# Moving VectorE's copy of results behind two subtractions in a block of the expert stage

## The edit

In VectorE's step, the copy of y of block k-3, with its waits, now stands after `xT_lo` and `w_lo` of block k and ahead of the gated products of block k-1. The instructions themselves, and the other engines' programs, are the same.

```diff
                     def block_of(k, u):
-                        if live(k, 3):
-                            dve.wait_ge(y_done, k - 2)
-                            if live_prior(k, 5):
-                                dve.wait_ge(st[(u - 3) % 2], half(k - 5, u - 5))
-                            if isinstance(k, int) and k == 4:
-                                table_of_blocks(4)
-                            V.tensor_copy(ys[:, (u - 3) % 2, :, :].rearrange("p t c -> p (t c)"), banks[7][:, 0:2 * C]).then_inc(y_copied, 1)
                         if live(k, 0):
                             dve.wait_ge(hi_done, k + 1)
...
                             dve.wait_ge(w_hi_done, k + 1)
                             V.tensor_tensor(w_lo[:, u % 2, :], w_raw[:, u, :], w_hi[:, u % 2, :].bitcast(f32), ALU.subtract).then_inc(w_lo_done, 1)
+                        if live(k, 3):
+                            dve.wait_ge(y_done, k - 2)
+                            if live_prior(k, 5):
+                                dve.wait_ge(st[(u - 3) % 2], half(k - 5, u - 5))
+                            if isinstance(k, int) and k == 4:
+                                table_of_blocks(4)
+                            V.tensor_copy(ys[:, (u - 3) % 2, :, :].rearrange("p t c -> p (t c)"), banks[7][:, 0:2 * C]).then_inc(y_copied, 1)
                         if live(k, 1):
                             par = (u - 1) % 2
```

## What the kernel has to compute

```python
flat = _rmsnorm(x, ln2_w).reshape(-1, Cx)                     # 8192 tokens x 128
probs = jax.nn.softmax(flat @ router_w.T, axis=-1)
tp, ti = jax.lax.top_k(probs, TOPK)
...
for e in range(NE):                                            # 8 experts, hidden size 341
    hh = jax.nn.silu(flat @ w1[e].T) * (flat @ w3[e].T)
    out = out + weights[:, e:e + 1] * (hh @ w2[e].T)
return x + out.reshape(Bx, Tx, Cx)
```

## The kernel as it stood

| | before |
|---|---|
| time, median of 3 runs | 890.93 us (890.72 to 891.1) |
| the profiled execution | 889.38 us, span 887.5 us |
| TensorE matmul busy | 842.0 us, 95% of the span |
| VectorE busy | 727.6 us, 82% |
| ScalarE busy | 552.4 us, 62% |
| copies of y, line 1773 | 71, first at 286.3 us, last at 549.1 us |
| mean granted TensorE clock | 0.984 of full |

### Profiler output for the unedited kernel

The page is one execution under the profiler, slowest core; times in us unless marked ns, Lnnn a source line. Parts: engine busy times, 40 slices in busy tenths (PEclk is TensorE's granted clock), DMA queues, the critical chain, the costliest instruction groups (busy, mean ns, idle before and its releaser), DMA issues.

```text
span 887.5 us, 23631 instructions
## 1 busy us (share of the span) xinstructions
PE 842.0 (95%) x6722; PEld 676.0 (76%) x6723; DVE 727.6 (82%) x2864; ACT 552.4 (62%) x1167; POOL 434.5 (49%) x428
## 2 busy tenths in 40 slices
PE   8999999999856999999999998799999999999998
PEld 8788889888745999999999998455555555555553
DVE  5899999999846897777777877888888888888863
ACT  4798989989734566666666653455555555555564
POOL 3348888887767900320200022855556666666300
PEclk9999999999967999999999999999999999999999
DMA  4612121213115766666666651333334443433322
GB/s 124 183 31 74 57 68 56 71 56 107 45 35 160 224 178 165 180 178 170 168 175 163 182 139 37 116 114 118 114 114 123 136 142 129 131 119 113 101 84 95
DMA packets 102414, 105.95 MB, mean 119 GB/s; under 512 B 27102, under 2 KB 86384, under 8 KB 100176
## 3 DMA queue, kind: packets, MB, share of 16 engines
q1 hardware_dynamic: 91808, 86.36, 33.2%
q0 software_dynamic: 8880, 18.19, 6.5%
q10 hardware_dynamic: 1664, 0.66, 0.3%
HBM read 79.94 MB, written 25.23 MB: 118 GB/s over the span
## 4 chain that ended last, share of the span: by engine, by line
PE 38%; issue 14%; POOL 11%; DVE 4%; ACT 1%; DMA 1%; ACTq 0%; POOLq 0%; DVEq 0%; SPq 0%
PE banks L2216 15%; PE banks L2253 10%; POOL expert_rows L1538 8%; PE banks L2377 3%; PE banks L2369 2%; PE banks L2345 2%; PE banks L2228 2%; POOL rs_c L1556 1%; POOL xb_c L1548 1%; PE banks L2285 1%; DMA slots_out<-ys 1%; PE banks L2274 1%; ACT h L1622 1%; DVE w_lo L1790 0%; DVE base_all L1912 0%
## 5 line engine op out<-in xcount | busy, mean ns | idle before, releaser
L1538 POOL DMA_INDIRECT expert_rows<-slots_out,slot_c x128 | 147.0, 1149 | 88.3 <-DVE ys L1773 57.1
L371 POOL DMA_INDIRECT slots_in<-flat,slot_now x120 | 120.7, 1005 | 35.2 <-issue 34.5
L2216 PE MATMUL banks<-xT_hi,w_hi 128*128 128x256 f32 (+1 forms) x426 | 125.7, 295 | 0.6 <-DVE w_lo L1790 0.6
L2216 PE MATMUL banks<-xT_hi,w_lo 128*128 128x256 f32 (+1 forms) x426 | 119.7, 281 | 0.0
L2216 PE MATMUL banks<-xT_lo,w_hi 128*128 128x256 f32 (+1 forms) x426 | 119.3, 280 | 0.0
L2253 PE MATMUL banks<-w_sb,prod 128*128 (+1 forms) x852 | 107.0, 275 | 2.8 <-DVE ys L1773 2.8
L2253 PEld LDWEIGHTS banks<-w_sb,prod 128*128 128x128 f32 (+1 forms) x852 | 101.2, 191 | 3.3 <-issue 3.2
L2216 PEld LDWEIGHTS banks<-xT_hi,w_hi 128*128 128x128 f32 (+1 forms) x426 | 75.1, 176 | 1.1 <-issue 1.1
L2216 PEld LDWEIGHTS banks<-xT_lo,w_hi 128*128 128x128 f32 (+1 forms) x426 | 75.4, 177 | 0.0
L2216 PEld LDWEIGHTS banks<-xT_hi,w_lo 128*128 128x128 f32 (+1 forms) x426 | 75.2, 176 | 0.0
L2345 PE MATMUL banks<-f_hi,ew_hi 128*128 128x512 f32 x96 | 65.4, 681 | 9.2 <-ACT h L1622 8.9
(11 more groups left out here) (312 smaller groups left out, 2404.2 us busy)
## 6 DMA issues: line engine op xcount, KB each, us to landing
gate_bc<-gates_dram SPq DMA_DIRECT2D x16, 1536.0 KB
w_raw<-in_w SPq DMA_DIRECT2D x71, 342.0 KB, 3.4
xs<-slots_in SPq DMA_DIRECT2D x71, 128.0 KB, 2.7
slots_out<-ys SPq DMA_DIRECT2D x71, 128.0 KB, 3.2
base_all<-in_x SPq DMA_DIRECT2D x16, 256.0 KB, 3.1
out<-ob SPq DMA_DIRECT2D x16, 256.0 KB, 2.6
slots_in<-zrow SPq DMA_DIRECT2D x20, 128.0 KB, 3.0
adjt<-in_adj_t SPq DMA_DIRECT2D x32, 64.0 KB
```

The costliest lines, as they stand in the source:

```text
L371: G.indirect_dma_start(out=slots_in, out_offset=bass.IndirectOffsetOnAxis(ap=slot_now0[p][:, n:n + 1], axis=0), in_=flat[p][:, n // 2, :], ...
L1538: G.indirect_dma_start(out=rows[p][:, n, :], out_offset=None, in_=slots_out[0:filled(g) * R, :], in_offset=bass.IndirectOffsetOnAxis(ap=sl ...
L2216: last = T.matmul(banks[bank][0:m, half * R:(half + 1) * R], ww[:, par, n * HIDP + c * P:n * HIDP + c * P + m], xx[:, par, :], start=q == ...
```

## Expected

The prediction took TensorE to bound the kernel where the change acts: 68 steps x 0.47 = 32 us, plus 2 us for last steps and restart, so 890.9 + 34 = 925 us, with a range of 915 to 937 us.

## Timing with the edit

Run time went up by 4.4%.

| | before | after |
|---|---|---|
| time, median | 890.58 us (10 runs) | 929.66 us (10 runs) |
| ratio after / before | | 1.0445, 95% interval 1.0422 to 1.0469 |
| the profiled execution | 889.38 us, span 887.5 us | 931.9 us, span 930.1 us |
| up to the expert stage (its first product) | 279.6 us | 283.0 us |
| expert stage, to the end of the last copy of y | 269.9 us | 310.2 us |

The kernel became slower by 39.1 us, and the loss lies in the stage that was changed: 310.2 - 269.9 = 40.3 us in the two profiled executions, of which the rest gives 1.1 us back. (The last three rows are the spans cut at the first line 2216 row, which is the first hidden product, and at the end of the last copy. The spans differ by 42.6 us, more than the medians: 3.4 us lie ahead of the stage, in code that did not change, where the mean granted clock was 0.96 before and 0.94 after.

The account below looks back on a forecast made before the run.

Parts of the forecast that it names:

- TensorE bounds the stage before: From 400 to 450 us TensorE is busy for all 50.00 us at full clock, VectorE for 36.81 us.
- A slack of 1.5 us: Before the change, the copy of y ends at 421.07 and TensorE needs bank 7 only at 422.58.
- Other VectorE work can't move forward to make room: xT_lo waits for xT_hi, which waits for this step's transposes, and these stand behind the previous y on TensorE.
- The later gated products cost nothing: On VectorE the gated products come 0.42 us later, but they are needed a step later.
- The way to end not slower: y's weight loads are recorded before TensorE truly needs bank 7; time 891 us, chance of within 0.2% 0.04.
- the delay of 0.47 us per step: TensorE begins y at about 423.05, 0.47 us late, in each of 68 steps: 32 us.
- 2 us added for the last steps and the restart: 2 us for last steps with VectorE graph tiles ahead of the copy, and for TensorE's restart after a wait.
- 0.05 us from the signal between ScalarE and VectorE: Signal from copy's end to TensorE's y: some 0.05 us, as from xT_hi's end (421.23) to xT_lo's start (421.27).
- the forecast 4.16 us: Length of a step in the changed kernel, about 4.16 us for 3.69 us before.

## Afterwards

### Why the prediction was right, and where it was short

The main cause: the copy of y (the expert's results, 12 matmuls a step) releases the one bank, bank 7, into which TensorE writes the next y, and behind two subtractions the release comes after TensorE is ready. It recurs in every step (one step per block of 256 rows) because the previous y holds up the transposes from which those subtractions start. This is a ring: transposes, `xT_hi` on ScalarE, the subtractions `xT_lo` and `w_lo` on VectorE, copy, y, transposes. The step grew from 3.69 to 4.21 us, and the expert stage from 269.9 to 310.2 us. With the transposes moved ahead of the y behind which they stood on TensorE, and VectorE in the changed order, the kernel took 895.35 us, 1.0022 (0.9985 to 1.006) of the time before.

- TensorE bounds the stage before, at full clock, with VectorE at three quarters: right (50.00 and 36.81 us of 50). The slower stage kept the full clock, 1.00 from 400 to 450 us.
- A slack of 1.5 us between the copy and the next y, spent by the two subtractions: right. With the copy behind the first subtraction only, it ended 0.49 us ahead of y and the time was 890.8 us, ratio 0.9994; behind both, the time was 929.66 us.
- Other VectorE work can't move forward to make room: right. VectorE's wait for `xT_hi` rose from 16.8 to 97.9 us.
- The later gated products cost nothing: right, though they came 0.14 us later and not 0.42 us, since VectorE had waited there for ScalarE's SiLU before (it ended at 422.57, the product began at 422.60). Delayed alone, by an idle addition, to 2.88 us behind the transposes (2.73 us before, 2.87 us in the changed kernel), they left the time at 892.96 us, ratio 1.0018 (0.9985 to 1.0051).
- The way to end not slower, that y's weight loads are recorded before TensorE truly needs the bank: it did not happen. TensorE waited for the copy 68 times, where it had waited twice.
- The size was short: 34 us were forecast and 39.1 us came. The mis-sized term is the delay of 0.47 us per step, with 2 us added for the last steps and the restart. That term was also added up wrongly: from its own rows the copy ends at 422.54 + 0.42 = 422.96 and y begins at 423.01, 0.43 us late, which would have made 31 us instead of 34 us. So a slip in the sum hid a part of what the signal was under-priced by, and that the forecast came as near as it did is in part luck.

What was mis-sized can be read from the starts of `xT_hi` in each of the 71 blocks, 0 to 70, in both traces, counted from the first block. Blocks 16 to 59 are worked on in a loop of the program, four steps to a turn, 11 turns. The lag of the changed kernel grows by 8.1 us up to block 16, by 24.7 us over the 44 steps inside the loop, and by 6.4 us in the 10 steps behind it, in all 39.2 us. At 0.47 us a step it would have been 6.6 (14 steps), 20.7 and 4.7 us, and 2 us were added. So most of the shortfall arose in the loop.

First, the signal from a copy's end to TensorE's first weight load takes 0.24 us (copy to 438.87, y at 439.11), where the prediction took 0.05 us from the signal between ScalarE and VectorE, 0.19 us too little. This was partly offset: the copy starts 0.08 us before the recorded end of `w_lo` (437.67 + 0.86 = 438.53, copy at 438.45), and its start-to-start distances are 0.40 and 0.78 us. A plain step came to 4.21 us instead of the forecast 4.16 us (4.12 us, added up rightly). The Trainium skill ("Perfetto Trace Analysis", Per-engine timelines) says that the propagation of a semaphore behind an instruction's end stands in no record; the trace agrees in so far as those 0.24 us appear only as "issue". What they consist of was not tested.

Second, in the loop two of every four steps take 4.29 and 4.30 us instead of 4.21 us from `xT_hi` to `xT_hi` (starts 428.18, 432.46, 436.76, 440.97), 0.17 us in all: 11 turns, about 2 us. From y to y the same 0.17 us falls on one step. Their period is that of the loop's body. Before the change four steps took 14.76 us, exactly 4 x 3.69, because TensorE always had work waiting, and a late step (3.76 us) was made up by the next (3.62 us). That these are the engines' jumps back to the loop's start is read from the period, not tested.

Third, some of the last steps take VectorE's graph tiles (small pieces of the second layer's graph step, which stand among the last blocks) into the ring. From block 67 to 68 a step took 5.10 us for 4.12 us before, a loss of 0.98 us. The rows, first of the kernel before, then of the changed kernel:

```profile
526.39 0.47 ACT L1605 ACTIVATE xT_hi<-banks,ln 128x256 fp32r<-128x256 f32 x1 [1.18 <-PE banks L2228]
...
530.51 0.48 ACT L1605 ACTIVATE xT_hi<-banks,ln 128x256 fp32r<-128x256 f32 x1 [1.18 <-PE banks L2228]
```

```profile
566.19 0.47 ACT L1605 ACTIVATE xT_hi<-banks,ln 128x256 fp32r<-128x256 f32 x1 [2.15 <-PE banks L2228]
566.69 0.29 DVE L1777 COPY tT_c<-banks 128x128 f32<-128x128 f32 x1 [2.13 <-ACT xT_hi L1605]
566.90 0.34 DVE L1762 SCALAR_TENSOR_TENSOR base_all<-banks,deg,xb_c 128x128 f32<-128x128 f32 x1
567.16 0.47 DVE L1780 SCALAR_TENSOR_TENSOR xT_lo<-banks,ln,xT_hi 128x256 fp32r<-128x256 f32 x1
...
568.33 0.42 DVE L1790 COPY ys<-banks 128x256 f32<-128x256 f32 x1
...
571.29 0.47 ACT L1605 ACTIVATE xT_hi<-banks,ln 128x256 fp32r<-128x256 f32 x1 [2.17 <-PE banks L2228]
```

The two tiles push `xT_lo` 0.47 us back (566.69 to 567.16), and the copy with it. Such tiles were free while the copy stood ahead of them. Three steps lost 0.98 us each in this way and two more lost 0.7 and 0.8 us. One step gave 0.14 us back, since the kernel before had itself lost time there, at block 65 (5.10 us). The 2 us that the prediction added for the tiles and the restart were about right for the tiles and left nothing for the restart and the loop.

### What to carry to other kernels

An instruction that frees a buffer for the bounding engine has a deadline of its own, however idle its engine is: read the slack from its end to the next use, and move it only within that. Then ask whether what now stands ahead of it depends, through other engines, on the very work that waits for the release; if so, the delay beyond the slack is paid once per step. A ring can be cut on either side: the early copy did it on VectorE, and transposes ahead of y did it on TensorE (895.35 us). When a ring is priced, every link gets its measured handover, and each work placed ahead of the release is followed back to what it waits for itself. With the copy behind the gated products too, the kernel took 1007.45 us (one run), above the 985 to 1000 us expected, because those products wait for a SiLU that waits for the late TensorE.

### What the runs showed of the hardware

- A stopped TensorE started its weight load 0.24 us behind the end of VectorE's copy in the changed kernel (438.87 to 439.11) and as late with the copy last in the block (430.60 to 430.84). In a plain step `xT_lo` on VectorE started 0.04 us behind the end of `xT_hi` on ScalarE (437.23 to 437.27). The handover price taken from one pair of engines did not hold for the other.
- TensorE's busy time rose with the stalls, from 842.0 to 864.2 us, for the same 6722 matmuls: 19.3 of the 22.2 us are in the expert stage (265.8 to 285.1 us). The mean record of y's matmuls went from 275 to 284 ns. The times of transposes, hidden products and y, each taken by itself, rose by only 8.9 us in that stage (302.1 to 311.0 us), so more than half of the 19.3 us is overlap of records that is gone: records that had overlapped their neighbours' now stand beside a gap. The weight loads of y showed 38.3 us of idle time and the matmuls 24.5 us. The stall was better read from the length of a step (3.69 to 4.21 us) than from either.
